# Second attention: z one pair ahead, weight splits placed around the layer norm, router's choice moved into the expert stage

## The chip, the cores and the metric

The kernel runs as one program on the 8 cores of one Trainium2 chip. Each core computes 16 of the 128 sequences (1,024 tokens of 128 features) on its own, and no core talks to another. The metric is device time of the slowest core in microseconds. All rows below are of core 3, the slowest core of the profiled execution.

## The reference, cut to what matters

The function is a block of two gated layers, each an attention and a mixture of experts, in float32. The change touches its second half:

```
x = x + tanh(g_xattn[1]) * attention_1(layernorm(x), ctx, mask, Wq, Wkv, Wout, b_out)
x = x + tanh(g_ffn[1])   * experts_1(layernorm(x), router_w, w1, b1, w2, b2)

attention_1: q = z @ Wq.T; k, v = split(ctx @ Wkv.T); 16 heads of 64
             softmax(q k^T / 8 + mask) v, then @ Wout.T + b_out
experts_1:   logits = z @ router_w.T (8 experts); the top 2 of each token,
             weights = softmax over these two
             every expert: h = gelu(z @ w1.T + b1) (512 wide); y = h @ w2.T + b2
             out = sum over the chosen two of weight * y
```

Here `z` is the layer norm of `x`. All 8 experts are computed for every token, and the ones that were not chosen get weight zero.

## The kernel before, in words

**Tiles.** A core's 1,024 tokens are 8 tiles of 128 tokens. Two tiles make a pair (4 pairs), four tiles a group (2 groups). The attention works by pairs, the experts by groups. A product in full float32 precision is made of three fast ones: every factor is split into a high part and a low part (value minus high part), and TensorE adds high*high, high*low and low*high. So each tile has copies ("high") and subtractions ("low") on ScalarE, VectorE or GpSimd.

**Stages.** Four blocks follow each other with all engines joined between them: first attention, first experts, second attention (`attention_1`, about 178 to 284 us), second experts (`experts_1`, about 284 to 386 us). The order inside a block is written out by hand: each engine has its own list of instructions, executed in that order, and semaphores hold an instruction back until its inputs are there. Whatever stands behind a waiting instruction in the same list waits with it.

**Second attention, per pair i.** TensorE's list is: scores of tile 0, [for i = 1 and 2: turn z of pair i+1 (L1397)], scores of tile 1, output projection of pair i-1 (L1359), queries (L356) and keys (L1291) of pair i+1, turn the probabilities (L1336), weigh the values (L1344) tile by tile with the values of pair i+1 (L1303) between. VectorE subtracts the row maximum (L1151), sums the exponentials and inverts (L1160), adds the projected output of pair i-1 to x (`update`, L1143) and takes its statistics, copies values out of PSUM (`keep_values`, L1139) and makes the low part of the weighed values (`output_low`, L1166). ScalarE does the exponential (L1261), copies queries, keys and turned probabilities out of PSUM and makes the high part of the weighed values (`output_high`, L1239). GpSimd multiplies the probabilities by the inverse sums (`normalize`, L1104), and in the gaps loads and splits the expert weights w1 in 8 chunks (`load` L1112, `split` L1117: a copy, a drain, a subtraction): two chunks after pair 0, three after pair 1, three after pair 2.

**Layer norm.** `variance` (L63), `guess` and `refine` (L89, L97) are short VectorE instructions on 4 values per lane with a drain after each group; refine runs three times. In pair 0 this chain is run for tiles 4 to 7, whose x has just got the first experts' result (L1193 to L1196); its z is used for pairs 2 and 3. In pair 2 it is run for tiles 0 to 3, for the router (L1203). `fa.normalize` (L335) is the scaling that makes z of a pair of tiles; TensorE transposes it (`turn_z`, L340), ScalarE makes the high part (L346), VectorE the low part (L352), and the queries (L356) need both.

**Router of the second experts.** `f1.normalize` (L135) makes z of group 0 at the start of pair 3, TensorE turns it between the two scores of pair 3 (L1400), computes the logits (L158) and VectorE does the rest: `compare_logits` (L275), `count_before` (L186), `choose_two` (L281), ScalarE a tanh (L290), VectorE `weigh_two` (L294). TensorE turns the weights (L301), ScalarE copies them out (L307), and SyncE stores them to DRAM and loads them back spread over all lanes (L313, L1473).

**Second experts.** 64 steps g (2 groups of 32). At step g TensorE makes the up product of step g (3 matmuls, L1511 to L1513) and the down product of step g-6 (L1494 to L1496). ScalarE applies the gelu (L1548) and makes the high part (L1539); VectorE makes the low part (`low`, L1569) and every fourth step adds an expert's result times its weight to the total (`combine`, L1581), at steps with g % 4 == 1. There are 2 PSUM banks for expert results, so the down products of expert k+2 wait for combine k (L1491). Group 1's norm, router and weights are spread over the steps of group 0 (`q == ...` in each list). The bank in which the weights of group 0 are turned is the one that expert 1's down products use from step 10 on.

## Time and profile before

| What | us |
|---|---|
| Median of 3 runs (388.32 to 462.31) | 389.28 |
| The profiled execution's own time | 388.21 |
| Its span, core 3 (all cores 378.8 to 386.3) | 386.3 |
| TensorE busy (85% of the span) | 327.3 |
| VectorE busy (74%) | 285.5 |
| ScalarE busy (56%) | 214.5 |
| GpSimd busy (37%) | 141.7 |

The span runs from the core's first to its last instruction. The profiled execution's own time is 1.9 us more than the span. PE is TensorE's matmuls, DVE VectorE, ACT ScalarE, POOL GpSimd, SP SyncE. The busy share is an average over four stages; which engine holds the end up is read stretch by stretch.

### The profile page before, as it was taken

How to read it: one execution, taken by the hardware profiler on the slowest of the kernel's cores; microseconds unless marked ns; L12 is line 12 of the kernel's file. 1: busy time of each engine (PE TensorE's matmuls, PEld its weight loads, DVE VectorE, ACT ScalarE, POOL GpSimd, SP SyncE). 2: the span in 40 equal slices, each digit the busy share in tenths (PEclk: the TensorE clock that was granted, in tenths of full speed). 3: DMA queues.
4: the chain of work that ended last, by engine and by line, in shares of the span. 5: the costliest groups of instructions: out<-in, count | busy, mean ns of one | idle time of the engine just before them, and what ended most of it. 6: DMA issues, size and time to landing. Idle time of an engine off the chain costs nothing. (4 is left out here: it accounts for less than half of the span.)

```text
span 386.3 us, 7104 instructions; the slowest of 8 cores (378.8 to 386.3 us)
## 1 busy us (share of the span) xinstructions
PE 327.3 (85%) x2682; PEld 262.5 (68%) x2682; DVE 285.5 (74%) x569; ACT 214.5 (56%) x364; POOL 141.7 (37%) x107
## 2 busy tenths in 40 slices
PE   0658987649999999999996998949599899999994
PEld 0447765437786777687774977837488677888883
DVE  2587768887958758744898758898728869777776
ACT  1676775624574543554570653713647667877770
POOL 3477874541544654542093466852200000000000
PEclk9978989588999999999996998968879989999998
DMA  4830412000000000001103012200007000420000
GB/s 121 221 136 7 127 61 68 2 1 3 0 0 3 0 1 2 0 1 61 50 7 105 2 58 67 78 24 0 2 3 218 2 0 1 162 59 28 2 0 27
DMA packets 7569, 16.50 MB, mean 43 GB/s; under 512 B 2016, under 2 KB 2656, under 8 KB 7536
## 3 DMA queue, kind: packets, MB, share of 16 engines
q1 hardware_dynamic: 5952, 11.80, 10.3%
q0 software_dynamic: 1152, 4.19, 3.4%
q8 instruction: 21, 0.34, 0.4%
q10 hardware_dynamic: 432, 0.07, 0.1%
q14 instruction: 12, 0.10, 0.1%
HBM read 15.50 MB, written 0.56 MB: 42 GB/s over the span
## 5 line engine op out<-in xcount | busy, mean ns | idle before, releaser
L915 POOL TENSOR_TENSOR e_hidden_lo<-e_hidden,e_hidden_hi 128x512 fp32r<-128x512 f32 x32 | 41.6, 1301 | 52.7 <-ACT e_hidden_hi L928 52.4
L1548 ACT ACTIVATE e_active<-e_up,b_sb 128x512 f32<-128x512 f32 x64 | 44.1, 693 | 21.3 <-PE e_up L1513 19.3
L1579 DVE TENSOR_TENSOR e_hidden_lo<-e_active,e_hidden_hi 128x512 fp32r<-128x512 f32 x64 | 43.7, 691 | 16.3 <-ACT e_hidden_hi L1539 14.7
L993 DVE TENSOR_TENSOR e_raised<-e_up,e_gated 128x512 f32<-128x512 f32 (+1 forms) x34 | 23.4, 689 | 22.0 <-PE e_up L843 16.6
L938 ACT ACTIVATE e_gated<-e_gate 128x512 f32<-128x512 f32 (+1 forms) x34 | 20.2, 595 | 24.6 <-PE e_gate L843 24.5
L928 ACT ACTIVATE e_hidden_hi<-e_hidden 128x512 fp32r<-128x512 f32 x34 | 21.3, 629 | 19.4 <-DVE e_hidden L975 19.2
L1539 ACT ACTIVATE e_hidden_hi<-e_active 128x512 fp32r<-128x512 f32 x48 | 30.1, 626 | 0.0
L1110 POOL TENSOR_TENSOR a_probs<-a_probs,a_rden 128x512 f32<-128x512 f32 x16 | 16.4, 1048 | 32.0 <-DVE a_rden L1164 32.0
L1511 PE MATMUL e_up<-zT_hi,w_hi 128*128 128x512 f32 x64 | 25.9, 405 | 0.3 <-PEq L1060 0.3
L1512 PE MATMUL e_up<-zT_lo,w_hi 128*128 128x512 f32 x64 | 25.8, 403 | 0.0
L1513 PE MATMUL e_up<-zT_hi,w_lo 128*128 128x512 f32 x64 | 25.7, 402 | 0.0
L717 PE MATMUL a_scores<-a_kz,a_qm 128*128 128x256 f32 x64 | 20.5, 477 | 3.2 <-ACT a_qm L612 3.2
L1261 ACT ACTIVATE a_probs<-a_probs 128x1024 f32<-128x1024 f32 x8 | 8.5, 1061 | 24.0 <-DVE a_probs L1157 24.0
L975 DVE TENSOR_TENSOR e_hidden<-e_spread,e_raised 128x512 f32<-128x512 f32 x32 | 21.8, 680 | 0.0
L463 POOL TENSOR_TENSOR a_probs<-a_probs,a_rden 128x1024 f32<-128x1024 f32 x8 | 15.2, 1902 | 17.2 <-DVE a_rden L534 17.2
L1141 DVE COPY a_values<-a_work 128x512 f32<-128x512 f32 x16 | 10.7, 681 | 11.4 <-PE a_work L1311 11.3
L717 PEld LDWEIGHTS a_scores<-a_kz,a_qm 128*128 128x128 f32 x64 | 14.6, 239 | 6.4 <-ACT a_qm L612 3.9
L841 PE MATMUL e_gate<-zT_hi,w_hi 128*128 128x512 f32 (+1 forms) x34 | 14.4, 422 | 4.6 <-PEq L376 4.6
L1126 POOL TENSOR_TENSOR w_lo<-a_staging,w_hi 128x1024 fp32r<-128x1024 f32 x6 | 14.2, 2371 | 8.4 <-issue 8.4
L468 POOL TENSOR_TENSOR w_lo<-a_staging,w_hi 128x1280 fp32r<-128x1280 f32 x5 | 14.6, 2935 | 0.0
L1331 PEld LDWEIGHTS a_scores<-a_keys,fa_q 64*64 64x64 f32 x512 | 11.6, 182 | 4.3 <-issue 4.3
L1511 PEld LDWEIGHTS e_up<-zT_hi,w_hi 128*128 128x128 f32 x64 | 12.1, 190 | 3.6 <-issue 0.6
(259 smaller groups left out, 993.3 us busy)
## 6 DMA issues: line engine op xcount, KB each, us to landing
a_staging<-in_w_moe POOLq DMA_DIRECT2D x8, 512.0 KB, 3.9
e_spread<-f_rows SPq DMA_DIRECT2D x16, 256.0 KB, 6.5
a_staging<-in_w_moe SPq DMA_DIRECT2D x5, 640.0 KB, 6.6
fa_q<-in_w_attn SPq DMA_DIRECT2D x4, 512.0 KB, 7.3
out<-x_sb SPq DMA_DIRECT2D x2, 256.0 KB, 2.0
x_sb<-in_x SPq DMA_DIRECT2D x1, 384.0 KB, 8.2
ctxT_sb<-in_ctxT SPq DMA_DIRECT2D x1, 384.0 KB, 8.2
a_v_in<-in_v_in SPq DMA_DIRECT2D x1, 320.0 KB, 8.8
```

The costliest lines, as they stand in the source:

```text
L717: last = pe.matmul(scores[:, t, half, :, b, :], q, kz[:, 2 * t + b, :, :], start=True, stop=True)
L915: pool.tensor_tensor(hidden_lo[:, g % RING, :], hidden[:, g % RING, :], hidden_hi[:, g % RING, :].bitcast(F32), ALU.subtract).then_inc(hid ...
L928: act.activation(hidden_hi[:, g % RING, :], hidden[:, g % RING, :], ACT.Copy, bias=0.0).then_inc(hidden_hi_ready, 1)
L938: act.activation(gated[0:m, g % 2, :], gate[0:m, g % 2, :], ACT.Silu, bias=0.0).then_inc(gated_ready, 1)
L975: dve.tensor_tensor(hidden[:, g % RING, :], spread[:, j % 2, :], raised[:, g % 2, :], ALU.mult).then_inc(hidden_ready, 1)
L993: dve.tensor_tensor(raised[0:m, g % 2, :], up[0:m, g % 2, :], gated[0:m, g % 2, :], ALU.mult).then_inc(raised_ready, 1)
L1511: pe.matmul(up[:, q % 4, :], w_hi, z_hi, start=True, stop=False)
L1512: pe.matmul(up[:, q % 4, :], w_hi, z_lo, start=False, stop=False)
L1513: pe.matmul(up[:, q % 4, :], w_lo, z_hi, start=False, stop=True).then_inc(up_mm, 1)
L1539: act.activation(hidden_hi[:, g % RING, :], active[:, g % 4, :], ACT.Copy, bias=0.0).then_inc(hi_ready, 1)
L1548: act.activation(active[:, q % 4, :], up[:, q % 4, :], ACT.Gelu, bias=s.b1[:, q:q + 1]).then_inc(active_ready, 1)
L1579: dve.tensor_tensor(lo, active[:, g % 4, :], hi.bitcast(F32), ALU.subtract).then_inc(lo_ready, 1)
```

## The change

Five things are moved, and nothing is computed that was not computed before.

- z of the second attention: `fa.normalize`, `turn_z`, `high_part` and `low_part` for pair i+2 are now done in pair i (for i = 0 and 1) instead of for pair i+1 in pair i (i = 1 and 2). On TensorE the transposes stand after the keys of pair i+1 and before the probabilities are turned.
- GpSimd's splits: chunks 0 and 1 before `normalize(0)`, then two after each of pairs 0, 1 and 2. Split 2 waits for a new semaphore `chained` that VectorE raises after the norm in pair 0, split 6 for its second raise after the norm in pair 2.
- The copies of values 0 and 1 of the next pair go from VectorE to ScalarE.
- The router's choice for group 0: only the copy of the logits stays in the attention. Comparison, counting, choosing and weighing go to VectorE's steps 0 to 4 of the second experts, the tanh to ScalarE's step 3, the turning of the weights to TensorE's step 6.
- In the second experts `combine` runs at g % 4 == 3, and group 1's norm and router run some steps later.

```diff
     def split(k):
         hi, lo = s.w1_chunk(k)
+        if k == 2:
+            pool.wait_ge(chained, 1)
         if k == 6:
+            pool.wait_ge(chained, 2)
             pool.wait_ge(fa.q_mm, 4 * N)
...
-    for i in range(N):
-        normalize(i)
-        for k in ((0, 1), (2, 3, 4), (5, 6, 7), ())[i]:
+    for i in range(-1, N):
+        if i >= 0:
+            normalize(i)
+        for k in ((0, 1), (2, 3), (4, 5), (6, 7), ())[i + 1]:
             split(k)
             if k + 2 < 8:
                 load(k + 2)
... VectorE, attention, pair i
-        if 0 < i < N - 1:
-            fa.normalize(dve, i + 1)
-        if last:
-            f1.normalize(dve, 0)
         softmax_shift(i, 0)
-        if 0 < i < N - 1:
-            fa.low_part(dve, i + 1, turned)
         softmax_shift(i, 1)
...
             s.ln.scale(dve, 4, 4)
-        if last:
-            for c in range(V_LATE, 4):
-                keep_values(i, c)
-            f1.compare_logits(dve, 0, for_experts)
+            fa.normalize(dve, 2)
+            dve.drain().then_inc(chained, 1)
         if i > 0:
             update(i - 1)
         if i == N - 2:
             s.ln.variance(dve, 0, 4)
             s.ln.scale(dve, 0, 4)
+            dve.drain().then_inc(chained, 1)
+        if i == 1:
+            fa.normalize(dve, 3)
+        if i < N - 2:
+            fa.low_part(dve, i + 2, turned)
         if last:
-            f1.count_before(dve)
-            f1.choose_two(dve)
+            f1.copy_logits(dve, 0, for_experts)
+            for c in range(V_LATE, 4):
+                keep_values(i, c)
...
+            if i == N - 2:
+                f1.normalize(dve, 0)
... TensorE, attention, pair i
         score(i, 0)
-        if 0 < i < N - 1:
...
-            fa.turn_z(pe, i + 1, turned)
         score(i, 1)
...
             for c in range(4):
                 make_keys(i + 1, c)
+        if i < N - 2:
+            if i > 0:
+                pe.wait_ge(x_new, i)
+            else:
+                pe.wait_ge(experts_added, 1)
+            fa.turn_z(pe, i + 2, turned)
         turn_probs(i, 0)
... ScalarE, attention, pair i
         output_high(i, 0)
-        if last:
-            f1.tanh(act, 0)
+        if not last:
+            keep_values(i + 1, 0)
+            keep_values(i + 1, 1)
         output_high(i, 1)
... TensorE, experts
+        if g == 4:
+            pe.wait_ge(f1.weights_ready, 1)
...
             if q == 0:
+                turn_attended()
+            if q == 6:
                 f1.turn_weights(pe, 0, for_weights)
-                turn_attended()
             if q == 12:
                 f1.turn_z(pe, 1, turned)
-            if q == 16:
+            if q == 17:
                 f1.logits(pe, 1, turned)
... ScalarE, experts
-            if q == 0:
+            if q == 3:
+                f1.tanh(act, 0)
+            if q == 7:
                 f1.keep_weights(act, 0, for_weights)
... VectorE, experts
         low(g)
-        if g % 4 == 1 and g > 8:
+        if g % 4 == 3 and g > 8:
             combine(g // 4 - 2)
         if n == 0:
+            if q == 0:
+                f1.compare_logits(dve)
+            if q == 1:
+                f1.count_before(dve)
             if q == 2:
+                f1.choose_two(dve)
+            if q == 4:
+                f1.weigh_two(dve, 0)
+            if q == 6:
                 s.ln.guess(dve, 4, 4)
-            if q in (3, 4, 5):
+            if q in (7, 8, 9):
                 s.ln.refine(dve, 4, 4)
-            if q == 6:
+            if q == 10:
                 f1.normalize(dve, 1)
```

## Rows read from the trace of the kernel before

**Rows 1.** Busy time by stretch: length; PE, PEld, DVE, ACT, POOL; clock; DMA share, GB/s.

```profile
195.60:213.60 18.00, 14.24 (x293) 10.38 (x291) 16.32 (x32) 5.75 (x12) 9.71 (x8) 0.81 0.20 60
229.60:236.30 6.70, 4.92 (x135) 3.70 (x133) 6.01 (x9) 1.30 (x2) 3.96 (x3) 0.77 0.25 81
255.30:263.40 8.10, 6.87 (x136) 5.30 (x136) 6.54 (x8) 1.45 (x3) 3.17 (x2) 0.50 0.01 2
278.90:284.70 5.80, 5.46 (x24) 5.20 (x25) 0.00 (x0) 0.38 (x2) 0.00 (x0) 0.53 0.00 0
305.30:312.40 7.10, 5.50 (x21) 4.43 (x21) 4.83 (x10) 2.32 (x5) 0.00 (x0) 0.76 0.00 0
312.40:373.10 60.70, 60.70 (x266) 48.68 (x265) 48.43 (x83) 46.20 (x78) 0.00 (x0) 1.00 0.13 40
```

**Rows 2.** Instructions in order of time, TensorE, second attention: start, duration, [idle before].

```profile
195.63 1.47 PE L1341 MATMUL a_scores<-ident_sb,a_probs 128*128 128x128 f32 x12
...
255.29 1.19 PE L1321 MATMUL a_scores<-mask_add,pick 128*128 128x512 f32 x2 [4.03 <-DVE a_o_lo L1169]
```

**Rows 3.** The same view, VectorE, pair 0: the norm of tiles 4 to 7.

```profile
194.56 0.81 DVE L61 BATCH_NORM_STATS2 ln_stats<-x_sb 128x6 f32<-128x128 f32 x4
...
198.86 2.23 DVE L92 TENSOR_SCALAR ln_rstd<-ln_var 128x4 int32<-128x4 int32 x1
...
204.54 0.16 DVE L104 SCALAR_TENSOR_TENSOR ln_rstd<-ln_step,ln_rstd 128x4 f32<-128x4 f32 x1
```

**Rows 4.** The same view, GpSimd, pairs 0 and 2.

```profile
193.33 4.05 POOL L1110 TENSOR_TENSOR a_probs<-a_probs,a_rden 128x512 f32<-128x512 f32 x4 [12.64 <-DVE a_rden L1164]
...
201.37 0.59 POOL L1115 DMA_DIRECT2D a_staging<-in_w_moe  x1 [0.30 <-POOL w_lo L1126]
...
205.23 2.36 POOL L1126 TENSOR_TENSOR w_lo<-a_staging,w_hi 128x1024 fp32r<-128x1024 f32 x1 [2.22 <-issue]
...
255.08 1.03 POOL L1124 CAST attn_hi<-a_staging 128x1024 fp32r<-128x1024 f32 x1
256.26 2.37 POOL L1126 TENSOR_TENSOR attn_lo<-a_staging,attn_hi 128x1024 fp32r<-128x1024 f32 x1 [0.15 <-issue]
```

**Rows 5.** The same view, VectorE, pairs 2 and 3.

```profile
243.73 0.94 DVE L67 TENSOR_TENSOR ln_mean<-ln_stats 128x4 f32<-128x4 f32 x1
...
252.42 0.16 DVE L104 SCALAR_TENSOR_TENSOR ln_rstd<-ln_step,ln_rstd 128x4 f32<-128x4 f32 x1
...
256.25 3.22 DVE L114 TENSOR_SCALAR z<-x_sb,ln_mean,ln_rstd 128x128 f32<-128x128 f32 x4
```

**Rows 6.** The same view, VectorE, second experts: a norm, then the choice of group 1.

```profile
287.46 0.17 DVE L67 TENSOR_TENSOR ln_mean<-ln_stats 128x4 f32<-128x4 f32 x1
...
288.50 0.69 DVE L1579 TENSOR_TENSOR e_hidden_lo<-e_active,e_hidden_hi 128x512 fp32r<-128x512 f32 x1
...
315.23 0.42 DVE L189 TENSOR_TENSOR equal<-equal,tri_sb 128x256 f32<-128x256 f32 x1
...
318.10 0.19 DVE L287 TENSOR_TENSOR f_shifted<-f_logit,f_middle 128x32 f32<-128x32 f32 x1
```

**Rows 7.** The same view, ScalarE, second experts: two gelus in a row.

```profile
290.34 1.27 ACT L1548 ACTIVATE e_active<-e_up,b_sb 128x512 f32<-128x512 f32 x2
```

**Rows 8.** The same view, TensorE, step 7 and the turning of z.

```profile
290.97 0.40 PE L1511 MATMUL e_up<-zT_hi,w_hi 128*128 128x512 f32 x1
...
299.29 0.60 PE L145 MATMUL late<-ident_sb,z 128*128 128x128 f32 x4
```

**Rows 9.** The same view, TensorE and VectorE, the last steps.

```profile
372.10 0.39 PE L1511 MATMUL e_up<-zT_hi,w_hi 128*128 128x512 f32 x1
...
377.70 0.40 PE L1494 MATMUL e_out_e<-e_hidden_hi,attn_hi 128*128 128x512 f32 x1
...
375.64 0.69 DVE L1579 TENSOR_TENSOR e_hidden_lo<-e_active,e_hidden_hi 128x512 fp32r<-128x512 f32 x1 [0.71 <-ACT e_hidden_hi L1539]
...
380.86 0.74 DVE L1585 SCALAR_TENSOR_TENSOR e_part<-e_out_e,b_sb,e_spread 128x512 f32<-128x512 f32 x1
```

More of the change, by code:

```diff
@@ L273, in __init__, with copy_logits @@
         self.weights_stored = ctx.enter_context(nc.semaphore("f1_weights_stored"))
-    def compare_logits(self, dve, n, bank):
+    def copy_logits(self, dve, n, bank):
         dve.wait_ge(self.logits_mm, n + 1)
@@ L278, in compare_logits @@
         dve.drain()
+    def compare_logits(self, dve):
         self.compare(dve, self.logit[:, :, :])
@@ L1205, in _ @@
                     s.ln.scale(dve, 0, 4)
-                if last:
-                    f1.count_before(dve)
-                    f1.choose_two(dve)
-                    output_low(i, 0, 0)
-                    output_low(i, 0, 1)
-                    f1.weigh_two(dve, 0)
-                    output_low(i, 1, 0)
-                    output_low(i, 1, 1)
-                else:
-                    keep_values(i + 1, 0)
-                    output_low(i, 0, 0)
-                    keep_values(i + 1, 1)
+                    dve.drain().then_inc(chained, 1)
[3 more added lines that the diff above has]
+                    fa.low_part(dve, i + 2, turned)
+                if last:
+                    f1.copy_logits(dve, 0, for_experts)
+                    for c in range(V_LATE, 4):
+                        keep_values(i, c)
+                    for t in range(2):
+                        output_low(i, t, 0)
+                        output_low(i, t, 1)
+                else:
+                    output_low(i, 0, 0)
                     output_low(i, 0, 1)
@@ L1256, in _ @@
                 last = i == N - 1
-                if 0 < i < N - 1:
-                    fa.high_part(act, i + 1, turned)
                 for t in range(2):
@@ L1273, in _ @@
                         keep_keys(i + 1, c)
+                if i < N - 2:
+                    fa.high_part(act, i + 2, turned)
                 for t in range(2):
@@ L1288, in bank_free @@
                     kind, i, c = ORDER[at - 3]
-                    pe.wait_ge({"q": fa.q_ready, "k": k_ready, "v": v_ready}[kind], 4 * i + c + 1)
+                    if kind == "v":
+                        pe.wait_ge(v_ready[c // 2], 2 * i + c % 2 + 1)
+                    else:
+                        pe.wait_ge(fa.q_ready if kind == "q" else k_ready, 4 * i + c + 1)
             def make_keys(i, c):
@@ L1406, in _ @@
                 if last:
+                    f1.logits(pe, 0, for_experts)
                     for c in range(V_LATE, 4):
@@ L1409, in _ @@
                     turn_y(i - 1)
-                    f1.logits(pe, 0, for_experts)
                 else:
+                    pe.wait_ge(fa.zT_ready, i + 2)
                     for c in range(4):
```

36 lines of the change are left out of this document (19 added, 17 removed).

## The prediction

> **What bounds the kernel now.** I read the busy time by stretch first, then TensorE's order of work in the second attention, then what VectorE and GpSimd did in the stretches where TensorE stood, and last the expert stage, because the diff moves work from the one into the other.
>
> The stretches [rows 1] show two kinds of time. From 312.4 to 373.1 us TensorE is busy for all of 60.70 us at clock 1.00: the expert stage is bound by TensorE once it runs, and nothing that delays it there is ever made good. In the second attention TensorE stands or runs slowly in places: 4.92 us of 6.70 busy around the scores of pair 2, 6.87 of 8.10 around those of pair 3, there at a granted clock of 0.50, which is the lower level of 1.2 GHz against 2.4 GHz. [rows 2] give the order. TensorE turns pair 0's probabilities at 195.63 without any wait, and it waits 4.03 us for VectorE's low parts before the scores of pair 3 at 255.29. VectorE is late there because of its layer norm. The norm of pair 0 starts behind the statistics at 194.56 and ends at 204.70 [rows 3]; the same variance chain with an idle GpSimd takes 288.50 - 287.46 = 1.04 us [rows 6], and its remaining 11 small steps take 0.24 us each (0.16 and the drain), so undisturbed all of it takes 3.7 us. One small step lasts 2.23 us here, which is about the length of a GpSimd subtraction (2.36); beside the first steps lie GpSimd's four products over the probabilities, 4.05 us [rows 3, 4]. So a small VectorE step waits for the GpSimd instruction that runs. In pair 2 the chain runs from 243.73 to 252.58 [rows 5]: 8.9 us, 5.2 lost.
>
> **Part 1, splits around the norm.** Splits 0 and 1 move ahead of normalize(0). Their loads are issued at the stage's start, and I estimate that both are there by 185. In the trace a subtraction stands until the load issued ahead of it has landed (2.22 us at 205.23), so from one load issue to the next are 6.5 us (201.37 to 207.9) [rows 4]. Split 0 has its next load out at about 188.0, split 1 at about 195.0, and normalize(0) starts at about 195.7 instead of 193.33. It then lies over nearly the whole norm of pair 0: its 4.05 us end at 199.8, the norm still has some 2.9 us to do, which gives 202.7, and two scalings of 0.3 make z of pair 2 ready at 203.3. Bounds: 199.7 with no overlap lost, 204.1 if all 4.05 are.
>
> **Part 2, z one pair ahead.** This is where the norm's place matters. TensorE now turns z of pair 2 before it turns pair 0's probabilities, so what began at 195.63 begins at 203.5. Between 195.6 and 213.6, where the output of pair 0 begins, TensorE was busy for 14.24 us at mean clock 0.81 [rows 1]. The slow part costs 0.19 x 18.0 = 3.4, so 10.9 are warm work. After nearly 8 us of standing the lower clock comes as it did before, and costs about 2.2 (the restarts in [rows 1] cost 0.47 x 5.8 = 2.7 and 0.24 x 7.1 = 1.7). So the output of pair 0 begins at 203.5 + 10.9 + 2.2 = 216.6: 3.0 late. Pair 1 is unchanged but for 0.4 of turning z. In pair 2 the scores lie back to back: 6.70 less 1.78 idle and 0.23 x 6.70 = 1.5 of slow clock are 3.4. The lateness of 3.4 is thus just paid back: the output of pair 1 begins where it did, at 236.3.
>
> **Part 3, the norm of pair 2.** VectorE starts it at 243.8 as before. Only normalize(2) lies beside it, up to about 245.2, and split 6 waits for the semaphore, so it ends near 248.5 instead of 252.6. The low parts come in time and the scores of pair 3 begin at 255.29 - 4.03 = 251.3: 4.0 gained. Then TensorE needs the router's z. VectorE makes it after the last low part. TensorE has weighed the last values at 251.3, ScalarE's two high parts (its two copies of values lie ahead of them) take 1.1 and the low part 0.7, so z is begun at 253.0 instead of 256.25 [rows 5]. But splits 6 and 7, released at 248.6, run to about 255.9 (copy 1.03 and subtraction 2.37 each, [rows 4]). Before, the four scalings took 3.22 us, as a subtraction began 0.01 us after the first of them [rows 4, 5]; the same order now gives z at 256.6, against 259.47: 2.9 earlier. TensorE stands 3.6 us for it and is cold, as before. The rest of pair 3 follows unchanged. With the router's choice gone from VectorE's queue the last low parts come an estimated 0.5 sooner. TensorE turns z at 256.9, 2.7 sooner than before. **The attention gains 2.7 + 0.5 = 3.2.**
>
> **Part 4, the choice in the expert stage.** VectorE's first low part is done at 288.7 (as before but for the 0.4 of turning weights, now later). Then, each with a low part of 0.6 between: comparison 0.84 (two steps as long as the 0.42 at 315.23), counting and choosing 2.45 together (315.23 to 318.29, less the low part of 0.6 between them) [rows 6]. That is 288.7 + 0.84 + 0.6 + 0.99 + 0.6 + 1.46 = 293.2. **ScalarE's tanh waits for it at step 3, and ScalarE's fifth gelu is queued behind the tanh.** With tanh 0.2, two gelus 1.14 [rows 7], the high copy 0.5, VectorE's low part 0.6 and the weighing 0.2, the weights are ready at 296.0. TensorE turns them at step 6. It began step 7 at 290.97 [rows 8], as it runs ahead through six steps without down products; here it is through with step 6's products 0.4 sooner, at 290.6, and stands 5.4 us. The weights are turned in 0.6, so step 7 begins at 296.7: 5.7. Cold restart 2.2 as above. At step 12 TensorE turns the second z, which stood at 299.29 [rows 8] and would stand 7.9 later at 307.2; its scaling moves from VectorE's step 6 to step 10, whose low part can start only some two steps behind TensorE, and takes 1.1 after it: 308.3, so 1.1 more. What goes away is the stall ahead of the second router's logits: 305.3 to 312.4 has 1.60 us idle and 0.24 x 7.1 = 1.7 of slow clock [rows 1], caused by a combine ahead of the low part on VectorE; the combine now comes two steps later. Sum 5.7 + 2.2 + 1.1 - 3.3 = **5.7 lost**.
>
> **Part 5, combine two steps later.** In the steady stretch VectorE's low part starts 3.54 us after its up product (372.10 to 375.64, [rows 9]). Combine k then ends 4.7 after the up product of its step, and TensorE needs the bank 4.9 after: 0.2 to spare, priced at nothing. If the cover fails it is the third rival. At the end the cover is gone: combine 13 is queued behind the last two low parts and is done at 379.5, so the down product of 377.70 waits 1.8, four of them take 2.8, and the last combine starts at 382.4 instead of 380.86 [rows 9]: **1.5 lost**.
>
> Additions that cost nothing: the drain before each semaphore on VectorE (0.1, inside the chains above); the weights' store and its eight loads on SyncE come later by as much as the weights, and combine 0, their first reader, moves two steps back as well.
>
> **Sum:** 388.2 - 3.2 + 5.7 + 1.5 = 392.2, against the profiled execution of 388.21 (span 386.3); the median of the runs shown is 389.28, 1.1 above it. I take **392**.
>
> **Rivals.** (A) *The router's z is quick.* If VectorE's four scalings at 253.0 run through between two GpSimd instructions, z is ready at 254.4 and TensorE is hardly cold; gain up to 3.7 more: 388.5. For it: several norm steps of 0.24 did pass between two GpSimd instructions. Against: the 3.22 us of [rows 5]. The Trainium skill ("SBUF — State Buffer", section "Who interferes with whom") says that whichever of the two issues first holds the port pair for its whole instruction; that rule leaves it open here, as VectorE's first scaling issues ahead of the second subtraction. By it alone the time would be 388.5; the trace agrees with the lock (2.23 us for one small step).
>
> (B) *The choice is hidden.* If the weights are ready when TensorE reaches step 6, it neither stands nor cools: 7.9 and the 1.1 of z go, 383.2, faster. It is decided at one point: weights ready before about 291. For it: VectorE is only half full in the first steps. Against: the sum above misses that point by 5 us. With A it would be 379.5, over 2% faster.
>
> (C) *Combine comes too late.* The 0.2 us to spare are less than one semaphore. If each of 14 combines holds TensorE by 0.3 to 0.5, that is 4 to 7: 396 to 399, more so if the tail's stand of 1.8 cools TensorE.
>
> (D) *z of pair 2 is early.* If normalize(0) starts at 193.3 as before, z is ready at 201.4 and 1.9 more is gained: 390.
>
> **Chances:** forecast 0.45, A 0.17, B 0.15 (half of it with A), C 0.18, D 0.05. The range reaches from B to just short of C's end, 384 to 399; the unknown sizes alone (cold restart 1.7 to 2.7 twice, z of pair 2 between 199.7 and 204.1, A's 3.7) give 386 to 395 around the forecast. A measurement of this kernel tells about 2% from no change, 7.8 us. Faster by over 2%: 0.10 (B with A, and what else may have been priced too high); slower: 0.18 (C); within: 0.72.
>
> **What would show it.** Right: TensorE idle for about 8 us behind 195.6 with z of VectorE as releaser; no wait, or under 1 us, at the scores of pair 3; TensorE idle for 5 us in the expert stage with the weights (line of weigh_two) as releaser, ScalarE idle at its tanh for 3 us; half clock behind both; a wait of TensorE of about 1.8 on combine near the end. Wrong: TensorE at 195.6 waiting less than 5 us, weights ready by 291, or idle slices between steps 14 and 60. The forecast fails most easily if VectorE's first steps in the expert stage start sooner than I place them.

## The result, and the profile after

The changed kernel takes 394.11 us (median of 4 runs, 393.51 to 394.6), the kernel before 389.0 beside it. The ratio is 1.0153, with a 95% interval of 1.0121 to 1.0186: slower by some 5.9 us (the two medians differ by 5.1), which is less than the 2% that counts as a difference here. Repeated on another chip the ratio was 1.0168 [1.0137, 1.0199]. The forecast was 392, range 384 to 399, "within 2%". (Executions in which the cores of one die were granted a lower clock than the others are left out of the ratios; in e9 and e10, below, at least six cores were granted a low clock in every execution, so their times are not compared.)

The profiled execution took 393.74 us, with a span of 392.0 on its slowest core, core 4; all rows of the changed kernel are of that core. First the spans by core:

```profile
core 3: 390.5 us, clock 0.934
core 4: 392.0 us, clock 0.931
...
core 6: 387.3 us, clock 0.939
```

In the profiled execution of before, core 3 stood out with 386.3 us against a median of 382.6. This matters below: my rows of before come from that core. So the stage table further down takes medians over all 8 cores. Besides, the scores of pair 0 begin at 185.05 us on core 3 of before and at 184.06 on core 4 of the changed kernel: a time read in the changed kernel's trace therefore stands against one that is 1.0 us larger in before.

Next, TensorE's waits over the whole span (engine, line <- what it waited for: us in all, times, longest):

```profile
PE late L345 <- DVE fa_z L114: 8.3, 1, 8.3
...
PE e_out_e L306 <- DVE f_weights L300: 5.3, 1, 5.3
...
PE a_work L145 <- DVE z L114: 3.5, 1, 3.5
PE e_out_e L1508 <- DVE e_part L1602: 3.5, 3, 1.7
...
PE late L1376 <- DVE a_o_lo L1178: 2.1, 1, 2.1
```

The first three were forecast at about 8, 5.4 and 3.6. The fourth is the combine: one of its three waits (1.7 us, near the end) was forecast at 1.8, the other two at nothing.

TensorE in order of time. The first four lines answer to [rows 2, 8], the last three to [rows 9] and to the stretches in [rows 1]:

```profile
203.14 0.66 PE L345 MATMUL late<-ident_sb,fa_z 128*128 128x128 f32 x2 [8.34 <-DVE fa_z L114]
...
251.50 0.73 PE L1335 MATMUL a_scores<-mask_add,pick 128*128 128x512 f32 x2
...
256.86 1.09 PE L145 MATMUL a_work<-ident_sb,z 128*128 128x128 f32 x4 [3.54 <-DVE z L114]
...
291.33 1.01 PE L306 MATMUL e_out_e<-ident_sb,f_weights 128*8 128x128 f32 x4 [5.32 <-DVE f_weights L300]
...
319.81 0.51 PE L1508 MATMUL e_out_e<-e_hidden_hi,attn_hi 128*128 128x512 f32 x1 [0.97 <-DVE e_part L1602]
...
326.43 0.50 PE L1508 MATMUL e_out_e<-e_hidden_hi,attn_hi 128*128 128x512 f32 x1 [0.79 <-DVE e_part L1602]
...
382.89 0.51 PE L1508 MATMUL e_out_e<-e_hidden_hi,attn_hi 128*128 128x512 f32 x1 [1.69 <-DVE e_part L1602]
```

The wait of 4.03 us ahead of the scores of pair 3 is gone. The stand of 8.34 us in pair 0, the one of 5.32 in the expert stage and the two on the combine at 319.81 and 326.43 are new.

Instructions in order of time, VectorE of the changed kernel in pair 0, against [rows 3]:

```profile
194.45 4.45 DVE L67 TENSOR_TENSOR ln_mean<-ln_stats 128x4 f32<-128x4 f32 x1
198.82 0.15 DVE L68 TENSOR_TENSOR ln_rstd<-ln_stats 128x4 f32<-128x4 f32 x1
...
202.39 0.60 DVE L114 TENSOR_SCALAR fa_z<-x_sb,ln_mean,ln_rstd 128x128 f32<-128x128 f32 x2
```

The same view, GpSimd, against [rows 4]:

```profile
194.83 4.04 POOL L1114 TENSOR_TENSOR a_probs<-a_probs,a_rden 128x512 f32<-128x512 f32 x4
```

One VectorE step on 4 values per lane, 0.15 us when nothing is in its way, lasted 4.45 us and ended with the fourth of GpSimd's products (198.87).

The changed kernel by stretch (same columns as [rows 1]):

```profile
195.60:213.60 18.00, 10.46 (x164) 8.85 (x168) 9.20 (x25) 6.01 (x11) 9.88 (x9) 0.72 0.20 59
...
280.05:291.33 11.28, 5.97 (x26) 4.57 (x27) 8.18 (x26) 7.33 (x14) 0.00 (x0) 0.95 0.01 1
291.33:304.47 13.14, 11.97 (x45) 9.23 (x45) 7.44 (x24) 6.89 (x12) 0.00 (x0) 0.78 0.46 100
304.47:315.17 10.70, 10.70 (x53) 8.87 (x52) 7.52 (x13) 7.88 (x14) 0.00 (x0) 1.00 0.26 77
315.17:334.60 19.43, 17.67 (x78) 13.64 (x77) 15.69 (x33) 13.18 (x24) 0.00 (x0) 1.00 0.01 1
334.60:378.24 43.64, 43.64 (x192) 35.27 (x191) 34.16 (x56) 33.30 (x55) 0.00 (x0) 1.00 0.21 55
```

TensorE is idle for 5.3 us before step 7, then partly at the lower of its two levels, 1.2 GHz instead of 2.4 (mean granted clock 0.78). It is full in 304 to 315, where it stood before ([rows 1], 305.3 to 312.4). It is idle for 1.76 us in 315 to 335, and full again from 335 to 378.

**The stages, by medians.** In each trace I took the starts of TensorE's instructions (first scores of pair 0; first output projection of each pair; first up product of steps 0, 7, 13, 20, 32, 63; last transposes) on each of the 8 cores, and the median over the cores of the differences. Before, changed, the repeat of the changed kernel ("again"), and the experiments, in us:

| From, to | before | changed | again | forecast change |
|---|---|---|---|---|
| pair 0's scores to its output | 28.5 | 31.9 | 31.8 | +3.0 |
| ... to output of pair 1 | 50.1 | 52.1 | 51.9 | 0 |
| ... to output of pair 2 | 77.1 | 75.8 | 74.6 | |
| ... to output of pair 3 | 92.6 | 90.5 | 89.7 | |
| ... to step 0 of the experts | 97.5 | 95.2 | 94.2 | -3.2 |
| steps 0 to 7 | 6.25 | 11.95 | 11.95 | +5.7 |
| steps 7 to 13 | 8.67 | 12.01 | 12.09 | +2.2 + 1.1 |
| steps 13 to 20 | 14.19 | 10.70 | 10.73 | -3.3 |
| steps 20 to 32 | 17.16 | 19.43 | 19.44 | 0 |
| steps 32 to 63 | 43.63 | 44.13 | 43.74 | 0 |
| step 63 to the last transposes | 7.53 | 9.43 | 9.43 | +1.5 |

The 44.13 for steps 32 to 63 is no part of the change: in that execution cores 0 to 3 were granted 0.96 on the mean from 334.6 to 378.2 us and took 44.5 to 44.8, cores 4 to 7 were granted 1.00 and took 43.6 to 43.8, as all cores did in the repeat.

| From, to | e1 | e2 | e3 | e4 | e5 | e6 | e7 | e8 | e13 |
|---|---|---|---|---|---|---|---|---|---|
| scores to output of pair 0 | 32.0 | 28.5 | 31.9 | 31.9 | 25.1 | 29.7 | 31.9 | 25.0 | 25.0 |
| ... to output of pair 2 | 75.8 | 77.3 | 75.4 | 75.6 | 70.1 | 75.1 | 72.0 | 66.8 | 66.6 |
| ... to step 0 | 96.9 | 95.8 | 94.6 | 95.1 | 89.6 | 95.5 | 91.9 | 87.4 | 86.1 |
| steps 0 to 13 | 14.9 | 23.7 | 19.0 | 24.0 | 24.1 | 24.1 | 23.8 | 14.9 | 18.3 |
| steps 13 to 32 | 30.2 | 30.1 | 30.2 | 29.1 | 30.2 | 30.2 | 30.2 | 29.5 | 29.2 |
| step 0 to last transposes | 96.3 | 107.1 | 102.4 | 104.0 | 107.4 | 107.5 | 107.1 | 95.8 | 98.4 |

### The profile page after: what moved, and what is told of

The parts are those of the page before. It is cut to its first block and busy times, and to the rows that moved or that the text cites. A ratio compares the mean times of both kernels' runs of the same rounds, so it can differ in the third digit from the quotient of the medians.

```text
span 392.0 us, 7109 instructions; the slowest of 8 cores (387.3 to 392.0 us)
## 1 busy us (share of the span) xinstructions
PE 323.9 (83%) x2682; PEld 260.9 (67%) x2682; DVE 277.1 (71%) x563; ACT 217.5 (56%) x370; POOL 141.7 (36%) x107
## 3 DMA queue, kind: packets, MB, share of 16 engines
q1 hardware_dynamic: 5952, 11.80, 10.7%
## 5 line engine op out<-in xcount | busy, mean ns | idle before, releaser
L1563 ACT ACTIVATE e_active<-e_up,b_sb 128x512 f32<-128x512 f32 x64 | 43.9, 689 | 24.1 <-PE e_up L1527 24.0
L719 PE MATMUL a_scores<-a_kz,a_qm 128*128 128x256 f32 x64 | 19.0, 449 | 3.2 <-ACT a_qm L614 3.2
L1178 DVE TENSOR_TENSOR a_o_lo<-a_scores,a_o_hi 128x512 fp32r<-128x512 f32 x16 | 10.4, 684 | 12.3 <-ACT a_o_hi L1255 12.3
L719 PEld LDWEIGHTS a_scores<-a_kz,a_qm 128*128 128x128 f32 x64 | 13.7, 226 | 6.0 <-ACT a_qm L614 3.9
L1508 PE MATMUL e_out_e<-e_hidden_hi,attn_hi 128*128 128x512 f32 x32 | 12.9, 404 | 3.5 <-DVE e_part L1602 3.5
```

Source lines behind the costliest of these rows:

```text
L719: last = pe.matmul(scores[:, t, half, :, b, :], q, kz[:, 2 * t + b, :, :], start=True, stop=True)
L1508: pe.matmul(out_e[:, k % 2, :], w_hi, hi, start=(r == 0), stop=False)
L1563: act.activation(active[:, q % 4, :], up[:, q % 4, :], ACT.Gelu, bias=s.b1[:, q:q + 1]).then_inc(active_ready, 1)
```

## The experiments

Theory: attention a little shorter, the expert stage longer because of waits on VectorE's queue. The rivals were those of the prediction. Each edit is against the changed kernel unless said otherwise.

**e1, the attention alone.** The changed attention, but the router's choice and the whole expert stage as before.

```
     f1.copy_logits(dve, 0, for_experts)
+    f1.compare_logits(dve)
...
+    f1.count_before(dve)
+    f1.choose_two(dve)
...
-                        if q == 6:
-                            f1.turn_weights(pe, 0, for_weights)
```

> The kernel after, with the router's choice for group 0 back in the attention and the expert stage as before; z one pair ahead, the placed splits and ScalarE's copies of values stay. Theory (the loss sits in the expert stage, the attention gains): 2 to 3 us faster than the kernel before, 386 to 387, with TensorE still idle for about 8 us in pair 0. Rival (the wait for z of pair 2 eats all that the attention gained, and the choice only added VectorE's relief): 389 or slower.

Measured: 384.54 us (384.06 to 384.9), ratio 0.9966 [0.995, 0.9981]: 1.3 us faster, less than the 2 to 3 expected. By the table step 0 is reached 0.6 us sooner than before, not 2.7. Output of pair 0 is 3.5 us late, and a part of that is never paid back; and with the choice still in VectorE's queue the output of pair 3 waits 3.4 us instead of 2.1. TensorE's waits in e1:

```profile
PE late L345 <- DVE fa_z L114: 8.4, 1, 8.4
PE a_work L145 <- DVE z L114: 3.4, 1, 3.4
PE late L1383 <- DVE a_o_lo L1178: 3.4, 1, 3.4
```

**e2, the choice alone.** Against the kernel before: its attention without the choice, and the changed expert stage.

```
-                    f1.compare_logits(dve, 0, for_experts)
+                    f1.copy_logits(dve, 0, for_experts)
...
-                    f1.count_before(dve)
-                    f1.choose_two(dve)
...
-                    f1.weigh_two(dve, 0)
```

> The attention of the kernel before (splits, z and copies of values where they were), with only the choice, combine and group 1's norm moved as in the change. Theory: the expert stage loses 7 to 8 us and the attention gains about 0.5 from VectorE's shorter queue: 396 to 397, slower than the kernel after. Rival (the attention's new order brings nothing, the choice costs what the whole change costs): 394, as the kernel after.

Measured: 395.25 us, ratio 1.0243 [1.0217, 1.027], 9.4 us slower. Step 0 is reached 1.7 us sooner (0.5 expected); from there to the last transposes it is 9.9 us longer (7 to 8 expected). TensorE's instructions in e2 show the same wait as in the changed kernel:

```profile
292.68 1.01 PE L306 MATMUL e_out_e<-ident_sb,f_weights 128*8 128x128 f32 x4 [5.31 <-DVE f_weights L300]
```

So the whole loss is in the moved choice with its late combine. e1 and e2 together give 8.1 us where the changed kernel lost 5.9 (6.5 again); the medians of the whole chains give -1.9 + 7.9 = 6.0, against +8.0 for the changed kernel and +7.1 for its repeat. I don't read anything into the 1 to 2 us between these.

**e3, weights turned at step 9.** ScalarE's tanh three steps later, VectorE's weighing one, TensorE's turn three.

```
-                        if q == 6:
+                        if q == 9:
                             f1.turn_weights(pe, 0, for_weights)
...
-                        if q == 3:
+                        if q == 6:
                             f1.tanh(act, 0)
-                        if q == 7:
+                        if q == 9:
...
-                        if q == 4:
+                        if q == 5:
                             f1.weigh_two(dve, 0)
```

> The kernel after with the tanh at ScalarE's step 6 instead of 3, the weighing at VectorE's step 5, TensorE turning the weights at step 9 instead of 6 and ScalarE keeping them at step 9. Theory (TensorE stands 5.3 us because it meets the wait at step 6 and ScalarE's gelus are queued behind the tanh): the stand shrinks to 1 to 2 us and the half clock behind it goes, 5 to 6 us faster than the kernel after: 388 to 389. Rival (VectorE's own work bounds the first ten steps, so the wait only moves to step 9 or 12): under 2 us faster, 392 or more.

Measured: four executions of 388.39, 390.08, 394.69 and 401.36 us, too scattered for a ratio. The two lowest lie 2.5 and 4.2 us above the kernel before beside them (385.89), where the changed kernel lay 5.9 and 6.5 above the one beside it: by these two the gain is 1.7 to 4.0 us, and the 5 to 6 expected are not shown. The stages, all of one execution, give more: the expert stage has 102.4 us instead of 107.4 to 107.8. Steps 0 to 7 take 5.8 us, as no gelu is queued behind a waiting tanh; steps 7 to 13 take 13.2 instead of 12.1, because what is next in line is now waited for. TensorE in e3:

```profile
292.30 0.60 PE L306 MATMUL e_out_e<-ident_sb,f_weights 128*8 128x128 f32 x4 [0.34 <-DVE f_weights L300]
...
294.42 0.50 PE L1508 MATMUL e_out_e<-e_hidden_hi,w_hi 128*128 128x512 f32 x1 [0.82 <-ACT f_weights_rows L313]
...
299.93 0.66 PE L145 MATMUL late<-ident_sb,z 128*128 128x128 f32 x4 [1.77 <-DVE z L114]
```

So what made TensorE stand 5.3 us is the place at which ScalarE and TensorE asked for the choice. It isn't wholly hidden by this: steps 0 to 13 take 19.0 us, against 24.0 in the changed kernel and 14.9 before. TensorE was granted 1.00 (2.4 GHz) from step 0 to step 13, so the slow restart went with the stand.

**e4, combine two steps sooner from step 20 on**, as before.

```
-                    if g % 4 == 3 and g > 8:
+                    if g > 8 and g % 4 == (3 if g < 20 else 1):
```

> The kernel after with combine at steps with g % 4 == 3 only up to step 19 and at g % 4 == 1 from step 21 on, as in the kernel before. Theory (three waits of TensorE on combine, 0.97, 0.79 and 1.69 us, and no other cost of the shift): 3.0 to 3.5 us faster than the kernel after, 390.7 to 391. Rival (the waits on combine only show up where TensorE would wait anyway, for example on low parts): under 1 us. Second rival (combine is the main loss): over 5 us.

Measured: 390.08 us, ratio 1.0111 [1.0084, 1.0138], some 1.6 to 2.2 us under the changed kernel's ratios, less than the 3.0 to 3.5 expected. By the stages it is 3.4 to 3.8 us: steps 20 to 32 18.36 instead of 19.43, step 63 to the last transposes 7.53 instead of 9.43. So the loss at the end is the late combine, all of it. Of the two waits between them, that of step 23 is gone and that of step 19, which this edit doesn't touch, remains. TensorE in e4:

```profile
319.78 0.50 PE L1508 MATMUL e_out_e<-e_hidden_hi,attn_hi 128*128 128x512 f32 x1 [0.96 <-DVE e_part L1602]
```

**a0, the changed kernel again**, beside the next three.

> The changed kernel itself, beside the three below on one chip, so that their differences have a common foot. Expected: 1.2 to 1.9% above the kernel before, as measured (ratio 1.0153). If it came out elsewhere, every difference below would be read against the new figure.

Measured: 393.72 us, ratio 1.0168 [1.0137, 1.0199].

**e5, z of pair 2 turned behind pair 0's values.**

```
-                if i < N - 2:
+                if i == 1:
                     fa.turn_z(pe, i + 2, turned)
...
                     make_values(i + 1, 3)
+                if i == 0:
+                    fa.turn_z(pe, i + 2, turned)
```

> Only TensorE's turn of z of pair 2 is moved, from ahead of pair 0's probabilities to behind pair 0's values (ScalarE's and VectorE's parts of it move likewise); where the norm and the splits lie stays as changed. Theory, early turn costs: TensorE stood 8.34 us for this z and then ran at half clock; with the turn some 14 us later z is long there, the stand goes, and output of pair 0 begins 2.5 to 3.5 us sooner. As nothing behind it waits for another engine until the router's z, that comes through to the end: 2.5 to 3.5 us less than the changed kernel (ratio to it 0.991 to 0.994). Rival, paid back anyway: pair 2 has slack that swallows the lateness, as the prediction's part 2 had it, so output of pair 0 begins sooner but the scores of pair 3 stay at 251.5: under 0.7 us.

Measured: 388.48 us, ratio 1.0042 [1.0027, 1.0057], 4.9 us under the changed kernel by the ratios, more than either theory said. The stand of 8.3 us is replaced by three short ones for GpSimd's products, of which this is the longest (TensorE in e5):

```profile
196.94 0.66 PE L1359 MATMUL a_scores<-ident_sb,a_probs 128*128 128x128 f32 x4 [1.57 <-POOL a_probs L1114]
```

Output of pair 0 begins 25.1 us behind its scores: 6.7 sooner than changed, and 3.4 sooner than before. That last part I had not seen coming. In pair 0 of before TensorE waited 2.75 us for a copy of values that was queued on VectorE behind the norm. The change puts two of the four copies on ScalarE, and that wait is gone in e5: it is 2.75 of the 3.4 us, and lay hidden under the stand for z. TensorE of the kernel before:

```profile
205.52 0.50 PE L1309 MATMUL a_work<-attn_hi,cT_hi 128*128 128x512 f32 x1 [2.75 <-DVE a_values L1141]
```

**e6, pair 0's products ahead of split 1** (GpSimd alone).

```
-                if k == 2:
+                if k == 1:
                     pool.wait_ge(chained, 1)
...
-                for k in ((0, 1), (2, 3), (4, 5), (6, 7), ())[i + 1]:
+                for k in ((0,), (1, 2, 3), (4, 5), (6, 7), ())[i + 1]:
```

> GpSimd alone is reordered: split 0, then pair 0's four products, then splits 1 to 3 behind the norm, instead of splits 0 and 1 ahead of the products. Theory, blocked step: in the changed kernel one small VectorE step of the norm (length 0.16 when free) lasted 4.45 us, from 194.45 to the end of the four products that began at 194.83. If a VectorE step gives way to every GpSimd instruction in a row, the norm ends 3.3 to 3.8 us behind the last product wherever that is; the products start when the sums are there, at about 193.3, so they end at about 197.4 and z comes 1.3 to 1.7 us sooner; TensorE's stand falls from 8.3 to about 6.8 us and the time by 1.2 to 1.7 us. Rival 1, the step is late for another reason (its statistics): z stays at 203 and the time is the same within 0.4 us. Rival 2, the later splits reach into the norm of pair 2 or the start of the experts: 1 us or more slower.

Measured: 394.83 us, ratio 1.0219 [1.0175, 1.0262]: slower than changed, rival 2. The first half of the theory held: z of pair 2 is waited for 5.7 us instead of 8.3, and output of pair 0 comes 2.1 sooner. But splits 1 to 3 now take GpSimd up to 219.8, the products of pair 1 start late, and VectorE's two scalings (0.60 together when free) meet them: the first, begun at 221.78 beside the second product, ended at 225.76, behind the last product (224.69) and the copy after it (225.67). VectorE in e6, two steps of pair 0's norm, then the scalings of pair 1:

```profile
194.54 0.95 DVE L67 TENSOR_TENSOR ln_mean<-ln_stats 128x4 f32<-128x4 f32 x1
...
195.49 1.01 DVE L69 TENSOR_TENSOR ln_var<-ln_stats 128x4 f32<-128x4 f32 x1
...
221.78 4.23 DVE L114 TENSOR_SCALAR fa_z<-x_sb,ln_mean,ln_rstd 128x128 f32<-128x128 f32 x2
```

GpSimd in e6:

```profile
210.68 2.37 POOL L1133 TENSOR_TENSOR w_lo<-a_staging,w_hi 128x1024 fp32r<-128x1024 f32 x1 [4.57 <-issue]
...
220.65 4.04 POOL L1114 TENSOR_TENSOR a_probs<-a_probs,a_rden 128x512 f32<-128x512 f32 x4
```

TensorE stands 2.59 us for z of pair 3. In pair 0 of this kernel the norm was merely slowed, two of its steps to about 1.0 us each. Whether a step loses one GpSimd product or all four goes with GpSimd's order: in the ten traces in which split 1 and the issue of a load run right up to pair 0's products, one step of the norm lasted 3.6 to 4.6 us on each of the 8 cores; in the four in which GpSimd was idle ahead of these products and began them before the norm (before, e2, e6, e10) no step lasted over 2.3. Why is not shown.

**e7, split 7 behind the router's z.**

```
                 if k == 7:
+                    pool.wait_ge(chained, 3)
...
                         f1.normalize(dve, 0)
+                        dve.drain().then_inc(chained, 1)
```

> One wait is added on GpSimd: split 7 starts only when VectorE's four scalings for the router's z are done. Theory, shared port: those scalings took 3.24 us beside split 7 and 1.1 us in the expert stage with GpSimd idle. Without split 7 beside them they take 1.1 us, TensorE stands about 1.4 instead of 3.5 us for z, the half clock behind it is shorter, and 2 to 3 us come through to the end (ratio to the changed kernel 0.992 to 0.995). This is the prediction's rival A, made to happen. Rival, the late low parts decide: the output of pair 3 waits 2.1 us for VectorE's low parts whatever the router does, so what is gained at z is lost there and under 0.7 us is left.

Measured: 390.0 us, ratio 1.0071 [1.0047, 1.0095], 3.7 us under the changed kernel (2 to 3 expected; by the stages step 0 is reached 2.3 to 3.3 us sooner). This is rival A made to happen. The four scalings take 1.11 us instead of 3.24, and the split comes after. VectorE in e7:

```profile
252.93 1.11 DVE L114 TENSOR_SCALAR z<-x_sb,ln_mean,ln_rstd 128x128 f32<-128x128 f32 x4
```

TensorE in e7:

```profile
254.18 0.63 PE L145 MATMUL a_work<-ident_sb,z 128*128 128x128 f32 x4 [1.41 <-DVE z L114]
```

**e9, the expert stage eased:** e3 and e4 together, and the second norm a step sooner.

```
-                            s.ln.guess(dve, 4, 4)
-                        if q in (7, 8, 9):
...
+                        if q == 5:
+                            s.ln.guess(dve, 4, 4)
+                        if q in (6, 7, 8):
```

> The attention stays as changed; only the expert stage is eased: ScalarE's tanh and VectorE's weighing one to three steps later, TensorE turns the weights at step 9 instead of 6, the second layer norm one step sooner than changed, and the combine two steps sooner from step 20 on. Theory, the stage's loss is made of waits on VectorE's queue: turning late alone took the first up product to the last transposes from about 108.0 to 102.4 us in another kernel, the combine alone from about 108.0 to 104.0. Together with the second z one step sooner I expect 98 to 100 us for that stretch, against 97.1 before, and so a time 7.5 to 9.5 us under the changed kernel: ratio to before 0.992 to 0.997. That is the prediction's rival B (choice hidden), made to happen. Rival, VectorE's work in the first twelve steps is the true bound and its queue only passes the lateness on: the stretch stays over 102 us and the ratio over 1.003.

Measured: 395.68 us, 1.0217 [1.017, 1.0265]. This can't be compared: TensorE was granted 0.81 on all cores from about 213 us on, long before the edited stage. Busy time of one stretch of 30 us, in e9:

```profile
330.00:360.00 30.00, 30.00 (x118) 24.98 (x117) 19.59 (x31) 21.05 (x35) 0.00 (x0) 0.81 0.29 80
```

The same stretch in the repeat of the changed kernel:

```profile
330.00:360.00 30.00, 30.00 (x132) 24.21 (x131) 23.12 (x38) 22.89 (x38) 0.00 (x0) 1.00 0.29 80
```

Equally busy, 118 matmuls instead of 132. TensorE's wait for the weights, 5.3 us in the changed kernel, is no longer among those of 0.2 us and more, and that for the second z is 0.5; but at the low clock TensorE also comes to these places later, so their sizes are read from e13, below.

**e10, SyncE issues GpSimd's loads**, on top of e6.

```
+        @block.sync
+        def _(sp):
+            for k in range(8):
+                if k > 1:
+                    sp.wait_ge(w_split, k - 1)
+                sp.dma_start(staging[:, k % 2, :], a["w_moe1"][:, k * 1024:(k + 1) * 1024]).then_inc(w_loaded[k % 2], 16)
```

> As the kernel with split 1 behind the norm, but SyncE issues the eight loads of the splits' staging instead of GpSimd. Theory, the drain waits for the load: a GpSimd subtraction behind a drain started 2.3 to 4.6 us after its copy when a load had been issued just ahead, and 0.22 us after it when not. With SyncE issuing, every subtraction follows its copy by 0.2 to 0.5 us, splits 1 to 3 are done by 213 instead of 219.8, pair 1's products start when their sums are there (about 219), the z of pair 3 is no longer late (TensorE stood 2.59 us for it), and the gain of the earlier norm of pair 0 (2.6 us at z of pair 2) comes through: 1.5 to 3 us under the changed kernel, ratio to before 1.009 to 1.013. Rival, the gap between copy and subtraction is GpSimd's own or the data is late: it stays 2 us or more, z of pair 3 stays late, and the ratio stays at 1.016 or above.

Measured: 400.94 us, at 0.77 to 0.80 on all cores of the profiled execution from 213 us on, so again not comparable. In two of the four executions, however, cores 6 and 7 were granted 0.94 to 0.95. They took 385.8 to 389.8 us (mean 387.3), against 386.7 to 391.8 (mean 389.4) in e6 and 387.3 to 391.7 (means 388.5 and 389.8) in the changed kernel. That fits the 1.5 to 3 us expected, but four spans of two cores show no more than that. The theory's step itself is seen: the gap between a split's copy and its subtraction, 4.57 us in e6, is 0.14 on every core, splits 1 to 3 are done by 211.9 instead of 219.8, and TensorE no longer waits for z of pair 3. GpSimd in e10, split 2:

```profile
204.49 1.04 POOL L1133 CAST w_hi<-a_staging 128x1024 fp32r<-128x1024 f32 x1
205.68 2.38 POOL L1135 TENSOR_TENSOR w_lo<-a_staging,w_hi 128x1024 fp32r<-128x1024 f32 x1
```

**e8, the candidate:** e1 with the edits of e5 and e7.

> The candidate: the changed attention with z of pair 2 turned behind pair 0's values and split 7 behind the router's z, and with the router's choice and the whole expert stage as they were before the change. Theory: the attention's gains add up. The changed attention with the old expert stage came out at a ratio of 0.9966 to before, the later turn of z took 4.9 us off the changed kernel, the later split 7 another 3.7. Together 0.9966 - 8.6/386.5: ratio 0.974 if they add in full, 0.981 if the router's part of it is partly lost to the choice, which again stands ahead of the last low parts on VectorE. Rival: the choice on VectorE's queue decides when the attention ends, so that what comes sooner in front waits there; then the ratio stays at 0.985 or above.

Measured: 376.1 us (5 runs), ratio 0.9745 [0.9721, 0.977]: 9.9 us faster than before, and the gains added up in full (0.974 was expected for that). Step 0 is reached 10.1 us sooner than before.

**e13, the same attention with the eased choice in the expert stage** (e5, e7 and e9 together).

> The same attention as in the candidate, but with the choice in the expert stage in its eased form (weights turned at step 9, second norm a step sooner, combine two steps sooner from step 20). Theory, waits only: TensorE no longer waits for the weights (5.3 us before) nor in the steady stretch for the combine (0.9 and 0.8 us in the changed kernel), so the last 100 us are about 1 to 3 longer than in the candidate (its combine at the end stays late by 1.9 us), and the attention's end is 1 to 2 shorter: ratio to before 0.972 to 0.985, within 2 us of the candidate. Rival, the clock: the eased kernel showed a granted clock of 0.81 from 213 to about 370 us on every core, in all its executions, where the kernel before beside it showed none of that. If denser work brings this about, the same is seen here and the ratio is 1.00 or above, whatever the waits do.

Measured: 376.49 us, ratio 0.973 [0.971, 0.9749], no different from e8, and TensorE was granted 1.00 from 275 to 370 us: the same eased expert stage that ran at 0.81 in e9. So the eased stage doesn't bring about the low clock by itself; what does is open. The choice in the experts now costs 2.6 us there (98.4 against 95.8) and gives 1.3 back in the attention (86.1 against 87.4). The 98.4 lie in the 98 to 100 that were expected for this stage in e9. Its waits are close to those of e3 (that for the second z is 1.0 instead of 1.8). TensorE in e13:

```profile
283.29 0.60 PE L306 MATMUL e_out_e<-ident_sb,f_weights 128*8 128x128 f32 x4 [0.34 <-DVE f_weights L300]
...
285.42 0.51 PE L1516 MATMUL e_out_e<-e_hidden_hi,w_hi 128*128 128x512 f32 x1 [0.83 <-ACT f_weights_rows L313]
```

## Why the prediction was right, and where it was off

The forecast of 392 against 394.11 is right in sign, and its range holds, but not every step of it is right, and that the total came so near is in part luck: the forecast adds 4.0 us to the profiled execution, and the chain of stages grew by 8.0 us in the trace of the changed kernel and by 7.1 in the repeat. The combine was short by 2.3 us in both traces; in the attention two misses of 2.1 and 1.2 us had opposite signs.

- **Part 1, right but for the norm's progress.** z of pair 2 was ready at 203.0 (202.39 and 0.60) against 203.3 forecast, TensorE stood 8.34 us against "nearly 8". Counted from the scores of pair 0, z was ready after 18.9 us against 18.3 forecast: this core was 1.0 us ahead from the start, and that hid it. The products ended where I had them (14.8 behind the scores), but I had 2.9 us of the norm left then, as it would advance a little beside them. 3.5 us were left (198.82 to 202.31), as the first step behind the statistics (L67) had stood through all four.
- **Part 2, mis-sized.** Output of pair 0 came 3.4 us late (3.0 forecast). That this was "just paid back" by output of pair 1 was wrong: 2.0 us of it remained (1.8 in the repeat). I had worked out the payback from core 3 ([rows 1], 229.6 to 236.3), and core 3 had longer stands there than the rest: it reached output of pair 1 in 51.3 us, the median core in 50.1. e5 shows what the early turn cost: 4.9 us of the whole.
- **Part 3, right in its mechanism.** The norm of pair 2 ended at 248.85 (248.5 forecast), the scores of pair 3 began at 251.5 without a wait (251.3), z was made in 3.24 us and TensorE stood 3.54 (3.6). These times are again from a core that was 1.0 us ahead; by the medians, the stretch from output of pair 1 to output of pair 2 shrank by 3.4 us (4.3 in the repeat), and the gain left at output of pair 2 is 1.4 (2.5), as 2.0 (1.8) were already spent in part 2.
- **The choice's absence from the attention, under-sized:** 0.5 us forecast, 1.7 measured (e2). The output of pair 3 waits 2.1 us for the last low parts instead of 3.4 (e1). The rest of the attention's change, e1, gave 0.6 where 2.7 was forecast. Attention in all: -2.3 (97.5 to 95.2), and -3.3 in the repeat, against -3.2.
- **Part 4, right.** The weights were ready 11.2 us behind step 0 (291.27 - 280.05) against 11.3 forecast (296.0 - 284.72), TensorE stood 5.32 against 5.4, steps 0 to 7 grew by 5.70 against 5.7, steps 7 to 13 by 3.3 against 3.3, and steps 13 to 20 shrank by 3.5 against 3.3. ScalarE's next gelus did queue behind the tanh (ScalarE of the changed kernel):

```profile
288.55 0.23 ACT L294 ACTIVATE f_shifted<-f_shifted 128x32 f32<-128x32 f32 x1 [3.20 <-DVE f_shifted L289]
288.68 1.25 ACT L1563 ACTIVATE e_active<-e_up,b_sb 128x512 f32<-128x512 f32 x2
```

- **Part 5, the term that was missing.** I priced the later combine at nothing between the start and the end, because it had 0.2 us to spare in the steady stretch. There that holds: 43.64 us busy of 43.64, and no wait on combine. But in steps 18 to 24 VectorE also does the second choice, ahead of the combine in the same queue, and then 0.2 is not enough. VectorE of the changed kernel:

```profile
316.84 0.42 DVE L189 TENSOR_TENSOR equal<-equal,tri_sb 128x256 f32<-128x256 f32 x1
317.33 0.43 DVE L192 TENSOR_TENSOR larger<-larger,equal 128x256 f32<-128x256 f32 x1
317.90 0.43 DVE L1594 CAST e_hidden_hi<-e_active 128x512 fp32r<-128x512 f32 x1
318.40 0.69 DVE L1596 TENSOR_TENSOR e_hidden_lo<-e_active,e_hidden_hi 128x512 fp32r<-128x512 f32 x1
319.01 0.74 DVE L1602 SCALAR_TENSOR_TENSOR e_part<-e_out_e,b_sb,e_spread 128x512 f32<-128x512 f32 x1
```

  The counting (two steps, 0.9 us) stands ahead of step 19's copy and low part, and these ahead of the combine, which starts at 319.01; TensorE stands 0.97 us for it, and 0.79 for the next, ahead of which the rest of the choice has gone. Steps 20 to 32 grew by 2.3 us. In effect that is rival C at two places instead of at fourteen, for another reason than the semaphore that I gave there. With the edit of e4 the second of the two waits goes, and the first, which it doesn't touch, stays. At the end 1.9 us were lost instead of 1.5.
- **The sum.** By the stages, expert stage +10.7 (107.84 against 97.16) instead of +7.2, attention -2.3 instead of -3.2: +8.4 (the medians of whole chains give +8.0, in the repeat +7.1); 0.5 of it is the lower clock of cores 0 to 3 in steps 32 to 63. The metric shows 5.9 (6.5 on the second chip). In part this is because the slowest core of before, in the profiled execution, was further behind its neighbours (386.3 against 382.6) than that of the changed kernel (392.0 against 390.95).
- **Rivals.** A did not happen by itself, as the second of two GpSimd splits lay over z; e7 made it happen, and it was worth 3.7 us by the ratios, where up to 3.7 had been priced. The Trainium skill ("SBUF — State Buffer", section "Who interferes with whom") says that the engine that issues first holds the shared port pair for its whole instruction and the other one blocks fully. The traces agree with the lock (3.24 against 1.11 us). They don't bear out, by the recorded starts, that the first to issue wins: the scaling that lost began at 253.72, the subtraction at 253.78. And they show more: a small step can lose to four GpSimd instructions in a row (4.45 us). B needed the weights by 291; they came at 291.27 on core 4, but TensorE asked for them at 286.0; with the asking moved (e3, e13) the wait is 0.34 us. D did not happen: the products started at 194.83, behind split 1.

What stays open: why nearly all cores were granted about 0.8 in e9 and e10, while the kernel before beside them on the same chip had core means of 0.925 to 0.956; neither was tried again. Apart from the two cores named, e10's order was not timed at full clock, so whether SyncE's loads would help e8 is not known.

## What to carry to other kernels

When a calculation moves to another stage, work out when its result is ready and place the asking for it (the transposing matmul, the function that other work queues behind) at that time: here TensorE stood 5.3 us for the same choice at step 6 and 0.3 at step 9, and steps 0 to 13 took 24.0 and 19.0 us. A margin read in the steady stretch holds only there; look for the steps where the same queue has something else ahead. And read a stand from all cores: the slowest core's can be longer than the rest (51.3 against 50.1 us to output of pair 1). A long stand can also hide a gain made beneath it (here the 2.75 us that TensorE no longer waits for a copy of values).

## What the runs showed of the hardware

- A VectorE step of 0.15 us that met GpSimd's run of four products ended only with the last: 4.45 us (changed), 4.48 (e5). In e6 two steps took about 1 us each beside the same run of products and the others passed. So the loss is between one instruction and the whole row, and which of the two it was went with GpSimd's order on all cores (see e6).
- The gap between GpSimd's copy and its subtraction, where a drain stands, was 2.2 to 4.6 us when GpSimd itself had just issued a load, 0.15 to 0.4 us otherwise, and 0.14 when SyncE issued the loads (e10: 1.04 us copy at 201.01, subtraction at 202.19). In the second attention of the 13 other traces, in all 416 cases of a load of GpSimd's own that landed behind the copy, the subtraction began 0.17 to 0.23 us after the landing. So the drain waits for that landing.
- With all 8 cores at dense matmuls TensorE was granted 1.00 on all of them from 330 to 378 us in the repeat of the changed kernel, 1.00 on cores 4 to 7 and 0.96 on cores 0 to 3 from 334.6 to 378.2 in its first trace, and 0.81 on all from 280 to 370 in e9.
